# The first layer's output product with features by tokens, from rounded halves

### Which function is being tuned?

```python
def _mamba2_forward(hidden_states, in_proj_w, conv_w, conv_b, dt_bias, A_log, D_param, norm_w, out_proj_w):
    proj = hidden_states @ in_proj_w          # gate, x, B, C, dt
    ...
    yr = yh.reshape(b, l, D_INNER)            # after convolution, SiLU and the scan
    hidden = yr * jax.nn.silu(gate)
    var = jnp.mean(hidden * hidden, axis=-1, keepdims=True)
    hidden = hidden * lax.rsqrt(var + EPS) * norm_w
    return hidden @ out_proj_w                # 4096 -> 256

x = _layernorm(x + _mamba2_forward(...))
```

### What was edited?

The output product is turned round: 128 features on partitions, 512 tokens as columns, twice. The output weights are now stationary and `hidden` is the moving operand. Each is split into a rounded high half and a low half (`fp32r`), and three products of halves are added. ScalarE rounds the high halves, with the norm weight applied to `hidden` there; VectorE makes the low halves with SCALAR_TENSOR_TENSOR. The 32 scalings of the output weights in the setup are gone. The sum now has to be transposed back: for the first half in two steps in the middle, two tiles in each, through the bank `ps_turn`; for the second half after the last step.

```diff
-                act.wait_ge(wo_loaded, 16)
-
-                def scale_out(tiles):
-                    for ct in tiles:
-                        act.activation(chip.m2_wo[:, ct, :], chip.m2_wo[:, ct, :], ACT.Copy,
-                                       scale=chip.m2_nw[:, ct:ct + 1]).then_inc(wo_scaled, 1)
-
-                scale_out(range(0, 6))
                 act.wait_ge(kv_turned, 1)
                 act.activation(chip.xa_kv_tok[:, :, :], ps_dt[:, 1, 0, :].rearrange("p (t c) -> p t c", t=TILES),
                                ACT.Copy).then_inc(kv_tok_kept, 1)
-                scale_out(range(6, 12))
...
-        out_raw = sb("out_raw", [P, 4, D])
+        wo_parts = [sb(n, [P, 2, D], F32R) for n in ("wo_high", "wo_low")]
+        hidden_parts = [sb(n, [P, 2, HALF_TOK], F32R) for n in ("hidden_high", "hidden_low")]
+        out_raw = sb("out_raw", [P, KD, HALF_TOK])
...
+        CLOSE, SUM, ADD, ADD_2, NORM = range(M2_CT + 1, M2_CT + 6)
+
+        def half_two_back(g, prev):
+            return 0 if prev == 0 or is_step(g, CLOSE) else 1
...
+                def round_hidden(n, q, half):
+
+                    act.wait_ge(hidden_ready, n + 1)
+                    wait_if_positive(act, out_made, n - 1)
+                    act.activation(hidden_parts[0][:, q, :], hidden[:, q, :], ACT.Copy,
+                                   scale=chip.m2_nw[:, bass.ds(n - M2_CT * half, 1)]).then_inc(hidden_high_ready, 1)
+
+                def round_wo(n, q, half):
+                    wait_if_positive(act, out_made, n - 1)
+                    wo = chip.m2_wo[:, bass.ds(n - M2_CT * half, 1), :].rearrange("p a d -> p (a d)")
+                    act.activation(wo_parts[0][:, q, :], wo, ACT.Copy).then_inc(wo_high_ready, 1)
...
                         exps(0)
+                        finish_two_back(g, q, lambda n, slot: round_hidden(n, slot, half_two_back(g, prev)))
...
+                    if not is_step(g, 0):
+                        round_wo(g - 1, 1 - q, prev)
+                    finish_last(g, q, lambda n, slot: round_hidden(n, slot, 1))
...
-                def output(n, q, half):
-
-                    pe.wait_ge(hidden_ready, n + 1)
-                    wo = chip.m2_wo[:, bass.ds(n - M2_CT * half, 1), :].rearrange("p a d -> p (a d)")
-                    for t in range(4):
-                        m = pe.matmul(ps_out[:, t // 2, t % 2, :], hidden[:, q, t * P:(t + 1) * P], wo,
-                                      start=False, stop=False)
+                    for k in range(KD):
+                        pe.matmul(ps_out[:, k, :], zeros[:, 0:P], zeros[:, :], start=True, stop=False)
+
+                def output(n, q):
+
+                    pe.wait_ge(hidden_low_ready, n + 1)
+                    pe.wait_ge(wo_low_ready, n + 1)
+                    for k in range(KD):
+                        for wo_part, hidden_part in ((0, 0), (0, 1), (1, 0)):
+                            m = pe.matmul(ps_out[:, k, :], wo_parts[wo_part][:, q, k * P:(k + 1) * P],
+                                          hidden_parts[hidden_part][:, q, :], start=False, stop=False)
                     m.then_inc(out_made, 1)
 
                 def close_out():
 
-                    for t in range(2):
-                        m = pe.matmul(ps_out[:, t, :, :].rearrange("p a d -> p (a d)"), zeros[:, 0:P], zeros[:, :],
-                                      start=False, stop=True)
+                    for k in range(KD):
+                        m = pe.matmul(ps_out[:, k, :], zeros[:, 0:P], zeros[:, :], start=False, stop=True)
                     m.then_inc(out_closed, 1)
+
+                def turn_out(ts, bank, done):
+
+                    pe.wait_ge(out_kept, KD * done)
+                    for t in ts:
+                        for k in range(KD):
+                            at = t % 2 * D + k * P
+                            m = pe.transpose(bank[:, at:at + P], out_raw[:, k, t * P:(t + 1) * P], chip.ident[:, :])
+                    m.then_inc(out_turned, 1)
...
+                    if is_step(g, ADD, ADD_2):
+                        pe.wait_ge(xdt_ready, g)
+                        turn_out((0, 1) if g == ADD else (2, 3), ps_turn, 1)
...
+                        if is_step(g, ADD, ADD_2):
+                            pe.wait_ge(out_read, 2 if g == ADD else 4)
...
+                pe.wait_ge(exp_ready, 4 * STEPS)
+
+                def keep_busy():
+
+                    for _ in range(6):
+                        pe.matmul(ps_diff[:, 0, :], zeros[:, 0:P], zeros[:, :], start=True, stop=True)
+
+                keep_busy()
+                pe.wait_ge(xs_ready, STEPS)
                 pe.wait_ge(gate_ready, STEPS)
-                for _ in range(12):
-                    pe.matmul(ps_g[:, :], zeros[:, 0:P], zeros[:, :], start=True, stop=True)
+                turn_out((0, 1), ps_x, 2)
+                turn_out((2, 3), ps_g, 2)
+                keep_busy()
 
...
+                def keep_out(done):
+                    dve.wait_ge(out_closed, done)
+                    for k in range(KD):
+                        dve.tensor_copy(out_raw[:, k, :], ps_out[:, k, :]).then_inc(out_kept, 1)
+
+                def add_out(half, ts, bank):
+
+                    dve.wait_ge(out_turned, 2 * half + ts[0] // 2 + 1)
+                    for t in ts:
+                        x = chip.x_tok[:, 4 * half + t, :]
+                        dve.scalar_tensor_tensor(out=x, in0=bank[:, t % 2 * D:(t % 2 + 1) * D], scalar=rms_inv[:, t:t + 1],
+                                                 in1=x, op0=ALU.mult, op1=ALU.add).then_inc(out_read, 1)
+
                 def step(g, q, u, half, prev):
                     has_prev = not (isinstance(g, int) and g == 0)
                     ct = None if half is None else g - M2_CT * half
 
                     def hide_previous():
                         dve.wait_ge(y_read, g)
-                        wait_if_positive(dve, out_made, g - 2)
+                        wait_if_positive(dve, hidden_high_ready, g - 2)
                         wait_if_positive(dve, square_ready, g - 2)
                         dve.tensor_tensor(hidden[:, 1 - q, :], ps_y[:, :], gate[:, 1 - q, :], ALU.mult).then_inc(hidden_ready, 1)
+
+                    def split_out(n, slot, half_n):
+
+                        tile = n - M2_CT * half_n
+                        dve.wait_ge(wo_high_ready, n + 1)
+                        wait_if_positive(dve, out_made, n - 1)
+                        wo = chip.m2_wo[:, bass.ds(tile, 1), :].rearrange("p a d -> p (a d)")
+                        dve.scalar_tensor_tensor(out=wo_parts[1][:, slot, :], in0=wo, scalar=1.0, in1=wo_parts[0][:, slot, :],
+                                                 op0=ALU.mult, op1=ALU.subtract).then_inc(wo_low_ready, 1)
+                        dve.wait_ge(hidden_high_ready, n + 1)
+                        dve.scalar_tensor_tensor(out=hidden_parts[1][:, slot, :], in0=hidden[:, slot, :],
+                                                 scalar=chip.m2_nw[:, bass.ds(tile, 1)], in1=hidden_parts[0][:, slot, :],
+                                                 op0=ALU.mult, op1=ALU.subtract).then_inc(hidden_low_ready, 1)
...
+                    finish_two_back(g, q, lambda n, slot: split_out(n, slot, half_two_back(g, prev)))
                     if half is not None:
                         dve.wait_ge(x_evac, g + 1)
...
+                    if is_step(g, ADD, ADD_2):
+                        dve.wait_ge(rms_inv_ready, 1)
+                        add_out(0, (0, 1) if g == ADD else (2, 3), ps_turn)
...
-                    if is_step(g, ADD, STEPS):
-                        n = g // M2_CT
-                        dve.wait_ge(rms_inv_ready, n)
-                        dve.wait_ge(out_kept, 2)
-                        for t in range(4):
-                            x = chip.x_tok[:, 4 * (n - 1) + t, :]
-                            made = out_raw[:, t, :] if n == 1 else ps_out[:, t // 2, t % 2, :]
-                            dve.scalar_tensor_tensor(out=x, in0=made, scalar=rms_inv[:, t:t + 1],
-                                                     in1=x, op0=ALU.mult, op1=ALU.add).then_inc(out_read, 1)
+                    if is_step(g, STEPS):
+                        keep_out(2)
+                        dve.wait_ge(rms_inv_ready, 2)
+                        add_out(1, (0, 1), ps_x)
+                        add_out(1, (2, 3), ps_g)
```

More of the change, by code:

```diff
@@ L486, in mamba2_setup @@
         loaded, vec_loaded, dt_made, bc_made = sem("loaded"), sem("vec_loaded"), sem("dt_made"), sem("bc_made")
-        wo_loaded, wo_scaled, parts_ready, parts_moved = sem("wo_loaded"), sem("wo_scaled"), sem("parts_ready"), sem("parts_moved")
+        wo_loaded, parts_ready, parts_moved = sem("wo_loaded"), sem("parts_ready"), sem("parts_moved")
         vec_ready, tables = sem("vec_ready"), sem("tables")
@@ L528, in _ @@
                 sp.wait_ge(parts_moved, 48)
+                sp.wait_ge(wo_loaded, 16)
```

(50 more changed lines are left out.)

### What does the profiler show before the change?

The page is one execution under the profiler, slowest core; times in us unless marked ns, Lnnn a source line. Parts: engine busy times, 40 slices in busy tenths (PEclk is TensorE's granted clock), DMA queues, the critical chain, the costliest instruction groups (busy, mean ns, idle before and its releaser), DMA issues. The chain is left out here.

```text
span 1470.6 us, 23646 instructions
## 1 busy us (share of the span) xinstructions
PE 1384.9 (94%) x7384; PEld 907.5 (62%) x7384; DVE 1075.6 (73%) x1739; ACT 977.2 (66%) x2068; POOL 787.7 (54%) x643
## 2 busy tenths in 40 slices
PE   6799999999999997996999999899998999999995
PEld 2578777877778773543555545555556855556663
DVE  4576666677667677586999988799896666565555
ACT  6777777776777762498998949799891334544442
POOL 5578787877787873202998940498894100000001
PEclk9899999999999999997999999999999999999997
DMA  7111011101011102001000000300001200000000
GB/s 275 35 36 36 29 36 36 36 29 35 30 36 36 36 8 71 2 0 64 1 1 1 1 0 1 132 0 1 1 1 38 86 1 1 1 1 1 1 0 29
DMA packets 19629, 42.75 MB, mean 29 GB/s; under 512 B 4604, under 2 KB 7876, under 8 KB 18788
## 3 DMA queue, kind: packets, MB, share of 16 engines
q1 hardware_dynamic: 19556, 41.83, 8.5%
HBM read 40.58 MB, written 1.05 MB: 28 GB/s over the span
## 5 line engine op out<-in xcount | busy, mean ns | idle before, releaser
L851 POOL TENSOR_TENSOR m2h_G<-m2h_G,m_cb 128x768 f32<-128x768 f32 x128 | 233.6, 1825 | 76.9 <-ACT m2h_G L893 76.8
L1053 DVE SCALAR_TENSOR_TENSOR m2h_conv<-m2h_ps_x,m_vec,m2h_conv 128x506 f32<-128x506 f32 (+2 forms) x192 | 143.1, 745 | 113.1 <-ACT m2h_conv L903 104.8
L893 ACT ACTIVATE m2h_G<-m2h_ps_diff,m_minus_cum_tok 128x256 f32<-128x256 f32 (+1 forms) x512 | 173.8, 423 | 31.1 <-PE m2h_ps_diff L969 30.6
L1694 POOL TENSOR_TENSOR fmr_state<-fmr_state,fmr_c_row 128x512 f32<-128x512 f32 x128 | 159.6, 1275 | 25.2 <-DVE fmr_state L1755 25.2
L1694 POOL TENSOR_TENSOR bmr_state<-bmr_state,bmr_c_row 128x512 f32<-128x512 f32 x128 | 159.7, 1277 | 24.5 <-DVE bmr_state L1755 24.5
L2364 POOL TENSOR_SCALAR rah_var_eps<-rah_mean_var 128x2 f32<-128x2 f32 x8 | 1.8, 230 | 278.3 <-DVE rah_mean_var L2678 278.3
L1814 PE MATMUL bmr_ps_y<-bmr_state,ident 128*128 128x512 f32 x256 | 127.6, 598 | 0.2
L1814 PE MATMUL fmr_ps_y<-fmr_state,ident 128*128 128x512 f32 x256 | 126.5, 594 | 0.2
L936 PE MATMUL m2h_ps_out<-m_wo,m2h_hidden 128*128 (+1 forms) x512 | 121.0, 379 | 0.1
L1755 DVE TENSOR_TENSOR_SCAN fmr_state<-fmr_decay,fmr_ps_inp 128x512 f32<-128x512 f32 x96 | 110.2, 1200 | 11.8 <-PE fmr_ps_inp L1802 8.7
L1755 DVE TENSOR_TENSOR_SCAN bmr_state<-bmr_decay,bmr_ps_inp 128x512 f32<-128x512 f32 x96 | 110.3, 1200 | 10.2 <-PE bmr_ps_inp L1802 6.2
(11 more groups left out here) (400 smaller groups left out, 3532.1 us busy)
## 6 DMA issues: line engine op xcount, KB each, us to landing
m_w<-in_m_w SPq DMA_DIRECT2D x64, 256.0 KB, 2.5
raw_w<-in_ra_w SPq DMA_DIRECT2D x8, 768.0 KB, 5.6
m_wo<-in_m_wo SPq DMA_DIRECT2D x1, 4096.0 KB, 16.9
m2s_factors<-in_L_ffn_factors SPq DMA_DIRECT2D x1, 2048.0 KB, 7.8
raw_w_r<-in_ra_w_r SPq DMA_DIRECT2D x8, 176.0 KB, 3.3
x_feat<-in_x_feat SPq DMA_DIRECT2D x1, 1024.0 KB, 5.1
x_tok<-in_x_tok SPq DMA_DIRECT2D x1, 1024.0 KB, 20.7
bm_w_xz<-in_fm_w_xz SPq DMA_DIRECT2D x1, 1024.0 KB, 5.6
```

Of the source, the lines that this page charges most:

```text
L851: pool.tensor_tensor(G[:, q, b, :, :], G[:, q, b, :, :], chip.m2_cb[:, 2 * half + b, :].unsqueeze(1).to_broadcast([P, 2, M2_BLOCKS]), ALU. ...
L893: e = act.activation(G[:, q, b, h, lo:hi], ps_diff[:, n % 2, lo:hi], ACT.Exp, bias=chip.m2_minus_cum_tok[:, 4 * half + 2 * b + j, h, bass. ...
L1053: m = dve.scalar_tensor_tensor(out=out, in0=ps_x[:, :].rearrange("p (b t) -> p b t", b=2)[:, :, 0:SEQ - back], scalar=chip.m2_vec[:, bass. ...
L1694: pool.tensor_tensor(state[:, j, :], state[:, j, :], c_row[:, S % 2, :], ALU.mult).then_inc(read_ready, 1)
```

### How long did it take before?

| what | before |
|---|---|
| median of 3 runs | 1471.35 us (1469.23 to 1472.22) |
| the profiled execution's own time | 1472.43 us |
| its span | 1470.6 us |
| mean granted TensorE clock | 0.976 |
| busy, 260 to 360 us (100 us of the 64 steps) | PE 98.14, ACT 69.13, DVE 72.81, POOL 77.86 us |

### What did the forecast say?

The prediction took TensorE to bound the kernel in the 64 steps. From 1471.4 us it took 20 (steps) and 4 (setup), added 5 (middle) and 3 (end), giving 1455 us, range 1445 to 1468.

### Faster or slower?

New time over old: 1.0265, so slower.

The changed kernel takes 1510.95 us (median of 4 runs, 1509.7 to 1513.94) against 1471.78 us before: ratio 1.0265, 95% interval 1.0248 to 1.0281. It is 39 us slower; 1455 us was forecast, with 0.08 for slower.

The account below looks back on a forecast made before the run.

Parts of the forecast that it names:

- the two subtractions: VectorE in each of the 64 steps: the added subtractions were to take about 0.68 and 0.4 us.
- Both subtractions fit into the wait before the first tap: VectorE, each step: both added subtractions were to fit into its 1.50 us wait before the first tap.
- the rival named in the forecast: Rounding, subtraction and first tap form one chain; taps 0.7 us later, step about 7.8 us, kernel about 1484 us; slower: 0.08.
- TensorE bounds the steps, so 0.35 us less of it is 20 us less: 64 steps: TensorE busy nearly always; 0.35 us less per step gives 22 us, counted as 20 because it is tight.
- TensorE's own gain: Output product, each step: six matmuls 0.23 us apart, 1.38 us, replace eight passes of 1.73 us, removing 0.35 us.
- ScalarE's slack: ScalarE, each step: the 0.62 us rounding fits its 0.69 us wait; about 6.9 us of work stays under 7.3 us.
- Setup: Before the steps: ScalarE loses 32 scalings that held up the second tanh, for which VectorE waited 3.49 us; 4 us gained.
- End: After the last step: rounding, subtraction and turning back of the sum add about 3 us.
- Middle: Two middle steps: transposes wait for two additions, about 2.2 us each, and add 0.6 us of TensorE each; some 5 us lost.

### Why was the prediction wrong?

**The main cause is a collision of VectorE with GpSimd.** The forecast priced the two subtractions that make the low halves at 0.68 and 0.4 us, from a VectorE instruction whose second input lies in PSUM. The new ones have both inputs in SBUF, and such an instruction stood still while GpSimd worked on SBUF. The subtraction for the output weights began beside GpSimd's 1.84 us multiplication in every steady step and took 1.83 us for 256 columns; with GpSimd idle at the end of the stage the same instruction took 0.41 us. With its second input taken from a PSUM bank (so that it holds other numbers) in all but five of its 64 occurrences it took 0.41 us, but the next subtraction took 1.66 us, and the kernel 1489.0 us; with both subtractions reading that bank, the kernel took 1469.0 us. With VectorE untouched and GpSimd's multiplication cut to 8 of 384 columns the subtraction took 0.41 us and the kernel 1466.5 us. So the collision costs 42 to 44 us, which is more than the whole loss of 39 us.

The Trainium skill, SBUF — State Buffer, section "SBUF: two separate sides", says that VectorE and GpSimd share a pair of SBUF ports, that a VectorE instruction with two SBUF inputs takes it against a GpSimd instruction that reads SBUF, and that whoever comes second waits for the whole instruction. The traces agree in both directions: VectorE's subtraction ended 0.29 us after GpSimd's multiplication, and GpSimd's own subtraction of 1.29 us took 1.56 us behind VectorE's. An estimate by this rule with the times of this trace: the subtraction begins 0.29 us into 1.84 us, waits 1.55 us and then takes its 0.41 us, 1.96 us in all; measured were 1.83 us, so that a part of its own time did not come after the release.

**"Both subtractions fit into the wait before the first tap" failed with it.** The forecast put them into the 1.50 us in which VectorE waits before the first of the three additions (taps) of the convolution. 0.4 and 0.7 us do go into it; 1.83 and 0.74 us did not. The first tap began 0.84 us after its input was there, xs (the convolved x, ready to be transposed) came later, and TensorE waited 1.09 us per step for it at the transposes. The step grew from 7.73 to 8.42 us. The outcome has the form of the rival named in the forecast, a chain through ScalarE and VectorE that starts each tap 0.7 us later, but the delay had another source: the rival had the added work lengthen the chain, whereas undisturbed subtractions left the step at 7.68 us. Its size was off too: 7.8 less 0.7 us puts the chain without a delay at about 7.1 us, where 7.67 us were measured. It gave 1484 us, although its own step of 7.8 us, with the terms outside the steps, comes to about 1480 us; 1511 us were measured. That its delay came near the measured 0.84 us is luck.

**"TensorE bounds the steps, so 0.35 us less of it is 20 us less" failed by itself.** TensorE was one of two bounds of nearly the same length. The other is a loop from the projection of x over ScalarE's evacuation, VectorE's taps, the tanh and xs to the transposes and the next projection. It is 7.67 us long: that is the step without the subtractions, and it is the step without the subtractions and without ScalarE's roundings as well (1461.6 and 1462.4 us). Against the 7.73 us of before only 0.06 us per step can be had, 4 us in all. With the subtractions undisturbed and one tap left out, the step went to 7.30 us, which is TensorE's own, and the kernel to 1445.0 us. In the profile before, a PE busy all of the time hid that loop, since nothing waited visibly for it.

**TensorE's own gain had nearly the forecast size, in part by luck.** Six matmuls 0.23 us apart were to take 1.38 us in place of 1.73 us. From the first of them to the next part of the step it was 1.59 us (read in the run with one tap left out), since a gap follows the last one, so the output product gives 0.14 us. The two exponents' arguments behind it became 0.20 us shorter and the transposes 0.07 us, which the forecast did not have; why they did is not shown.

**ScalarE's slack was there.** Its rounding of `hidden` took 0.75 us instead of the 0.62 us priced, and taking both roundings away changed nothing. The forecast counted 6.9 us of work per step on ScalarE and 6.8 us on VectorE. Both were too high: busy 145.5 and 137.4 of 200 us in the steady steps before, with the added 1.0 and 1.1 us, make 6.6 and 6.4 us, and the run with both subtractions undisturbed had 6.5 and 6.4 us.

**The terms outside the steady steps.** Setup: 4 us forecast, 3.4 us measured, and 1.9 to 4.3 us over the executions that share this setup (first gate between 50.38 and 52.74 us, against 54.63 us before). End: 3 us forecast, 3.2 us measured. Middle: 5 us forecast, about 1 us measured. There the seven intervals from the step that closes the first half on add 5.4 us above the steady step before and 6.3 us above it after. What made the forecast too high is not shown; one step's transposes there waited 2.1 us for xs in the kernel before, too.

**The sum with what the runs showed,** from the profiled execution before to that of the kernel whose subtractions read PSUM: -3.0 us in the steady steps, +2.6 us in the middle (where three occurrences of the subtractions are as in the change and still collide), -4.3 us in the setup and +3.2 us at the end. 1471.4 - 3.0 + 2.6 - 4.3 + 3.2 = 1470 us, beside 1469.0 us measured. The collision's 42 us more make the 1510.95 us of the change.

### What carries over to other kernels?

Before an elementwise instruction is put on VectorE, look where its inputs lie and what GpSimd does in the same stretch: a second SBUF input can cost it the rest of a GpSimd instruction, and the profile shows that as busy time of VectorE. Here, taking the second SBUF input from one such instruction only handed the stop to the next; take it from all of them, or place them in GpSimd's gaps (no run here tried the latter). And when an engine is busy all of the time, measure the recurrence behind it, start to start through every engine of one step, before its shorter work is counted as gain.

### What did the runs show of the hardware that was not expected?

- A SCALAR_TENSOR_TENSOR of 128x256 took 0.41 us alone and 1.83 us beside GpSimd's multiplication; one of 128x512 took 0.74 us alone, 1.66 us beside it and 1.85 us beside GpSimd's subtraction. The time of standing still is counted as the instruction's duration and as busy.
- However late it began, the held instruction of 256 columns ended 0.27 to 0.29 us after GpSimd's and the one of 512 columns 0.54 to 0.56 us after, each less than its own 0.41 and 0.74 us: the whole length does not follow the release.
- ScalarE's Copy of 128x512 from SBUF took 0.62 us without a scale and 0.75 us with one per partition.
